# Fuse and B-projection products of a two-layer model block, as three fp32r products of hi and low parts

### Which function is being tuned?

```python
# layer 1: H = 512, S = 128, G = 6 orders
approx_up = hidden_states @ up_w.T
approx_out = approx_up @ local_approx_output.T
for idx in range(G):
    m = idx + 1
    dterm = jnp.exp(log_delta * m - discount_factor[idx])
    ...
    tmp = dterm * approx_up
    ...
    approx_out = approx_out + tmp @ fuse_weight[:, :, idx].T
return approx_out + ffn_out          # ffn_out: gated feed-forward "A", 1248 hidden
# layer 2: gated feed-forward "B" with LoRA, 1376 hidden
# layer 3: Mamba2, 8 groups, state 128
proj = hidden_states @ in_proj_w.T
gate, xBC, dt = jnp.split(proj, [INTER, INTER + CONV_DIM], axis=-1)
# xBC: causal convolution of 4 taps, silu, split into x (8192), Bm and Cm (8 groups x 128)
```

### What does the change do?

The four fuse tiles move from the whole ring into the split path: the order becomes fuse 0, the last A2 tile, fuse 1 to 3, then feed-forward B. ScalarE makes high parts of the seven Taylor terms (128 x 256 each), GpSimd the low parts, and each fuse product becomes three. For groups 1 to 7 the B half of the tile (128 x 512) is split too, high by ScalarE and low by VectorE, and its products become three; the C half stays plain. ScalarE's share of the weight splitting now ends with the first tile of B (B13, 0) where it was the second; the rest is VectorE's.

```diff
-FUSE_FROM = 3
-SPLIT = ("tay", "A13", "A2", "B13", "B2", "dt", "x", "gate")
+SPLIT = ("tay", "A13", "A2", "fuse", "B13", "B2", "dt", "x", "gate")
...
+        if kind == "A":
+            order.append(("fuse", 0, W))
         for p in range(first_last(tiles) // 2, (tiles + 1) // 2):
             order.append((kind + "2", p, W))
     ffn("A", A_TILES)
-    for m in range(4):
+    for m in range(1, 4):
         order.append(("fuse", m, W))
...
-        SPLIT_A_FROM, SPLIT_A_TO = SPLIT_RING, nth["B13", 1]
+        SPLIT_A_FROM, SPLIT_A_TO = SPLIT_RING, nth["B13", 0]
...
+            for m in range(ORDERS + 1):
+                g.wait_ge(S.term_hi_done, m + 1)
+                g.tensor_tensor(term_lo[:, m, :], term_of(m), f32(term_hi[:, m, :]), ALU.subtract).then_inc(S.term_lo_done, 1)
+            g.wait_ge(S.term_lo_done, ORDERS + 1)
             g.wait_ge(S.lora_hi, 4)
...
-            feed_forward("A", 0, A_TILES, nth["B13", 1], taylor)
+            feed_forward("A", 0, A_TILES, nth["fuse", 3], taylor)
             for _ in taylor:
                 pass
+            split_upto(nth["fuse", 3])
             v.wait_ge(S.fused, 1)
...
+            def b_low(g):
+                v.wait_ge(S.b_hi_done, g)
+                v.tensor_tensor(b_lo[:, :], wtile("bc", g)[:, 0:D], f32(b_hi[:, :]), ALU.subtract)\
+                 .then_inc(S.b_lo_done, 1)
...
                     x_tokens(q - 1)
+                    if q % 2 and q // 2 + 1 < GROUPS:
+                        b_low(q // 2 + 1)
...
+            def term_high(m):
+
+                a.wait_ge(*((S.tay_step, 2 * m + 3) if m else (S.up_copied, 1)))
+                a.activation(term_hi[:, m, :], term_of(m), ACT.Copy).then_inc(S.term_hi_done, 1)
+
+            def b_high(g):
+                wait_w(a, "bc", g)
+                if g >= 2:
+                    wait_used(a, "bc", g - 1)
+                a.activation(b_hi[:, :], wtile("bc", g)[:, 0:D], ACT.Copy).then_inc(S.b_hi_done, 1)
...
-                high_upto(min(nth["A13", m] + SPLIT_RING, nth["B13", 1]))
+                high_upto(min(nth["A13", m] + SPLIT_RING, nth["fuse", 3]))
+                if m >= 2 and m - 2 <= ORDERS:
+                    term_high(m - 2)
...
+            high_upto(nth["B13", 0])
...
-                    if m % 2 == 0:
-                        wait_w(pe, "fuse", m // 2)
-                    w = wtile("fuse", m // 2)[:, D * (m % 2):D * (m % 2 + 1)]
+                    w = parts("fuse", m // 2, slice(D * (m % 2), D * (m % 2 + 1)))
                     s = slice(P * t, P * (t + 1))
-                    mm = pe.matmul(bank[t][:, :], up_s[:, s] if m == 0 else term[:, m - 1, s], w, start=False, stop=m == ORDERS)
+                    pe.wait_ge(S.term_lo_done, m + 1)
+                    mm = three_products(pe, bank[t][:, :], (term_hi[:, m, s], term_lo[:, m, s]), w, False, m == ORDERS)
...
-                products(bank[3][:, 0:N], w[:, 0:D], slice(0, N))
+                if g:
+                    pe.wait_ge(S.b_lo_done, g)
+                    split_products(bank[3][:, 0:N], (b_hi[:, :], b_lo[:, :]))
+                else:
+                    products(bank[3][:, 0:N], w[:, 0:D], slice(0, N))
```

More of the change, by code:

```diff
@@ L130, in load_order @@
             first = -1 if split else at[key[:2]] - WHOLE_AHEAD
-            if key[0] == "fuse":
-                first = FUSE_FROM + 2 * key[1]
             freed = at[keys[last][:2]] if last >= 0 else first
@@ L167, in program @@
         fact = sb("fact", [P, ORDERS])
-        lora_left = sb("lora_left", [P, (KT + B_TILES) * LR])
-        a2_raw = lora_left[:, KT * LR:].rearrange("p (n r) -> p n r", r=LR)[:, :, 0:RANK]
+        b_hi, b_lo = (sb(n, [P, D], F32R) for n in ("b_hi", "b_lo"))
         bca, bcs = sb("bc_conv", [P, N + P]), sb("bc_silu", [P, 2, N + P])
@@ L186, in program @@
         E = (sb("decay", [P, HPH, P]), hid[:, :, :].rearrange("p a (b c) -> p (a b) c", b=2))
+        with ExitStack() as orders:
+            term_hi, term_lo = (orders.enter_context(nc.sbuf_tensor(n, [P, ORDERS + 1, N], F32R)) for n in
+                                ("term_hi", "term_lo"))
         xps, xdt, xD = (sb(n, [P, 2, HC]) for n in ("x_past", "x_dt", "x_skip"))
@@ L204, in program @@
                 lora_a = early.enter_context(nc.sbuf_tensor("lora_a", [P, KT, 3, LR], F32))
+                lora_left = early.enter_context(nc.sbuf_tensor("lora_left", [P, (KT + B_TILES) * LR], F32))
+                a2_raw = lora_left[:, KT * LR:].rearrange("p (n r) -> p n r", r=LR)[:, :, 0:RANK]
             q13, q2 = (layer.enter_context(nc.sbuf_tensor(n, shape, FP8)) for n, shape in (
@@ L221, in program @@
             x_turned xT_ready xh_done xl_done x_added stat var_ready std_ready rstd_ready normed
-            up_copied fact_done fused tay_step silu_done hid_done hid_hi_done hid_ready lora_hi lora_lo low_mm low_hi low_ready low2_mm low2_hi low2_ready acc_done
+            up_copied fact_done fused tay_step term_hi_done term_lo_done b_hi_done b_lo_done silu_done hid_done hid_hi_done hid_ready lora_hi lora_lo low_mm low_hi low_ready low2_mm low2_hi low2_ready acc_done
             ones_set dt_a dt_v dt_turned dt_t_done tap conv x_silu bc_tap bc_conv bc_silu cb_mm cb_done
@@ L295, in program, with term_of @@
         LORA_HALVES = (slice(0, B_TILES * P + D), slice(B_TILES * P + D, 2 * B_TILES * P + D))
+        def term_of(m):
+            return term[:, m - 1, :] if m else up_s[:, :]
         def hidden_of(m):
@@ L1098, in _ @@
                     high(k)
+                if q % 2 and q // 2 + 1 < GROUPS:
+                    b_high(q // 2 + 1)
                 if q == 0:
@@ L1324, in fuse_products @@
                 for m, t in pairs:
-                    if m % 2 == 0:
-                        wait_w(pe, "fuse", m // 2)
-                    w = wtile("fuse", m // 2)[:, D * (m % 2):D * (m % 2 + 1)]
+                    w = parts("fuse", m // 2, slice(D * (m % 2), D * (m % 2 + 1)))
                     s = slice(P * t, P * (t + 1))
-                    mm = pe.matmul(bank[t][:, :], up_s[:, s] if m == 0 else term[:, m - 1, s], w, start=False, stop=m == ORDERS)
+                    pe.wait_ge(S.term_lo_done, m + 1)
+                    mm = three_products(pe, bank[t][:, :], (term_hi[:, m, s], term_lo[:, m, s]), w, False, m == ORDERS)
                     if t and (m % 2 or m == ORDERS):
-                        mm.then_inc(S.w_used, 1)
+                        mm.then_inc(S.split_used, 1)
                     elif m == ORDERS:
@@ L1335, in fuse_first @@
             def fuse_first():
-                pe.wait_ge(S.tay_step, TAY_STEPS)
                 fuse_products([(m, t) for m in range(FUSE_TOGETHER) for t in range(2)])
@@ L1561, in _ @@
                     d_down(p - 2)
-TAY_STEPS = 4 + 2 * ORDERS - 1
 def _tiles13(gate, up, tiles):
```

### What does the profiler show before the change?

The page is one execution under the profiler, slowest core; times in us unless marked ns, Lnnn a source line. Parts: engine busy times, 40 slices in busy tenths (PEclk is TensorE's granted clock), DMA queues, the critical chain, the costliest instruction groups (busy, mean ns, idle before and its releaser), DMA issues.

```text
span 493.5 us, 8017 instructions; the slowest of 8 cores (477.8 to 493.5 us)
## 1 busy us (share of the span) xinstructions
PE 462.8 (94%) x2873; PEld 383.1 (78%) x2873; DVE 377.0 (76%) x689; ACT 347.1 (70%) x579; POOL 251.0 (51%) x143
## 2 busy tenths in 40 slices
PE   8989998999979999999999999989999989898894
PEld 7978756999779899988779779758788777563783
DVE  3577676757689869679869679768889899775595
ACT  1345755433467999999988997896876996749453
POOL 0010050000012669788978796685867884864180
PEclk9999999999999999999999999998999999899998
DMA  7788993999964485876888989879676786447000
GB/s 200 220 252 258 265 226 69 247 260 258 289 231 142 135 248 170 259 207 206 203 277 239 265 268 271 181 234 285 137 260 189 230 306 213 142 152 262 0 1 23
DMA packets 32679, 102.15 MB, mean 207 GB/s; under 512 B 3600, under 2 KB 3728, under 8 KB 32608
## 3 DMA queue, kind: packets, MB, share of 16 engines
q1 hardware_dynamic: 21168, 75.08, 47.4%
q10 hardware_dynamic: 11296, 25.89, 22.2%
q0 software_dynamic: 176, 0.67, 0.7%
HBM read 101.27 MB, written 0.26 MB: 206 GB/s over the span
## 4 chain that ended last, share of the span: by engine, by line
PE 33%; DVE 22%; ACT 17%; DMA 17%; issue 6%; POOL 4%; ACTq 1%; DVEq 0%; POOLq 0%
DMA raw_ring<-w_x 8%; PE bank L1456 6%; DMA raw_ring<-w_B 5%; ACT w_hi L912 5%; PE bank L83 5%; PE bank L85 5%; PE bank L84 5%; DVE w_lo L513 3%; DVE x_conv_and_silu L703 3%; POOL w_lo L415 3%; PE bank L1436 2%; PE bank L1329 2%; DVE ternary L653 2%; PE bank L1249 2%; ACT stream L936 2%
## 5 line engine op out<-in xcount | busy, mean ns | idle before, releaser
L415 POOL TENSOR_TENSOR w_lo<-raw_ring,w_hi 128x1024 fp32r<-128x1024 f32 x62 | 157.1, 2554 | 136.3 <-DVE w_hi L497 78.1
L83 PE MATMUL bank<-x_turned_hi,w_hi 128*128 128x256 f32 x436 | 125.5, 288 | 3.4 <-DVE x_turned_lo L557 1.8
L84 PE MATMUL bank<-x_turned_lo,w_hi 128*128 128x256 f32 x436 | 123.3, 283 | 0.0
L85 PE MATMUL bank<-x_turned_hi,w_lo 128*128 128x256 f32 x436 | 123.1, 282 | 0.0
L912 ACT ACTIVATE w_hi<-raw_ring 128x1024 fp32r<-128x1024 f32 x75 | 77.3, 1050 | 22.4 <-DMA raw_ring<-w_x 15.1
L703 DVE SCALAR_TENSOR_TENSOR x_conv_and_silu<-bank,par,x_conv_and_silu 128x255 f32<-128x255 f32 (+2 forms) x192 | 77.4, 471 | 17.4 <-ACT x_conv_and_silu L1049 17.2
L83 PEld LDWEIGHTS bank<-x_turned_hi,w_hi 128*128 128x128 f32 x436 | 83.3, 191 | 7.3 <-DVE x_turned_lo L557 2.6
L84 PEld LDWEIGHTS bank<-x_turned_lo,w_hi 128*128 128x128 f32 x436 | 83.4, 191 | 1.0 <-issue 0.2
L85 PEld LDWEIGHTS bank<-x_turned_hi,w_lo 128*128 128x128 f32 x436 | 83.4, 191 | 0.0
L1456 PE MATMUL bank<-whole_ring,y_turned 128*128 128x512 f32 x128 | 58.9, 605 | 0.7 <-DMA whole_ring<-w_out 0.7
L653 DVE SCALAR_TENSOR_TENSOR ternary<-stream,thr,above 128x1024 fp8e4<-128x1024 f32 x24 | 38.9, 1643 | 24.1 <-ACT above L950 24.0
(11 more groups left out here) (189 smaller groups left out, 963.0 us busy)
## 6 DMA issues: line engine op xcount, KB each, us to landing
stream<-w_D ACTq DMA_DIRECT2D x48, 512.0 KB, 6.6
raw_ring<-w_x SPq DMA_DIRECT2D x32, 512.0 KB, 5.2
raw_ring<-w_gate SPq DMA_DIRECT2D x32, 512.0 KB, 7.3
whole_ring<-w_out SPq DMA_DIRECT2D x32, 512.0 KB, 7.8
raw_ring<-w_B SPq DMA_DIRECT2D x17, 512.0 KB, 7.8
raw_ring<-w_A SPq DMA_DIRECT2D x15, 512.0 KB, 5.9
whole_ring<-w_bc SPq DMA_DIRECT2D x8, 512.0 KB, 8.1
whole_ring<-w_fuse SPq DMA_DIRECT2D x4, 512.0 KB, 7.3
```

What stands on the lines that cost most here:

```text
L83: pe.matmul(out, lh, rh, start=start, stop=False)
L84: pe.matmul(out, lh, rl, start=False, stop=False)
L85: return pe.matmul(out, ll, rh, start=False, stop=stop)
L415: g.tensor_tensor(split_tile(w_lo, *n), wtile(*n), f32(split_tile(w_hi, *n)), ALU.subtract)\
```

### How fast was the old version?

| what | value |
|---|---|
| time, median of 3 runs | 494.34 us (490.95 to 497.66) |
| profiled execution, its own time | 495.4 us |
| span of its slowest core | 493.5 us (cores 477.8 to 493.5) |
| TensorE matmul busy | 462.8 us, 94% |
| VectorE / ScalarE / GpSimd busy | 377.0 / 347.1 / 251.0 us |
| HBM read | 101.27 MB |
| chain that ended last | PE 33%, DVE 22%, ACT 17%, DMA 17% |

### What was predicted before the run?

The prediction took TensorE itself to be the limit in the fuse and the chain to run through it in the later scan. Gains of 3.9 us against losses of 8.5 us gave +4.6, so 499 us, range 489 to 506.

### Faster or slower?

The kernel now needs 12.2% more time.

The change makes the kernel slower: 555.02 us median (552.84 to 556.06) against 494.6 us (490.95 to 497.66), a ratio of 1.122 with a 95% interval of 1.114 to 1.130, or 60.4 us.

What follows compares the result with a forecast made beforehand.

Steps and rivals of the forecast that it cites:

- a term that was put at 1.5 us: Scan, early half-steps: TensorE waits for the B low part, which VectorE starts only after its token work; about 1.5 us lost.
- The gain in the scan: Later scan: B half as twelve fp32r steps takes 1.44 us instead of 1.74; 0.3 us a group, some 1.5 us saved.
- 2.4 us won: Fuse: fourteen products, each as three fp32r ones at 0.69 us instead of 0.86, fall from 12.0 to 9.7 us.
- 2.5 us of waits: Fuse: TensorE waits for tile splits made where VectorE's subtraction took 5.72 us instead of 1.22; 2.5 us lost.
- 4.5 us at the start of B: Start of feed-forward B: splits behind the normalization take 7.0 us against 3.8, fourth tile loaded late; 4.5 us lost.
- The other side: Fuse splits ready in time, feed-forward A running ahead: fuse's 2.4 and scan's 1.5 us stay, little lost at B; about 490 us.

### Why was the prediction wrong?

The prediction was 499 us, with 489 to 506, and it gave a loss of over 2% a chance of 0.15; the kernel takes 555.0. That it would be slower was right, but the loss comes mostly from a term that was put at 1.5 us. The step that failed is this term of the sum: that in the scan TensorE waits for the low part of B only in the early half-steps, some 1.5 us in all. It waits at all seven split groups, 4.5 to 8.2 us each and 39.1 us in all.

**The main cause.** The change makes TensorE wait for VectorE at a place where it had not needed it, and VectorE is some microseconds behind there. Before, the B products needed only a loaded tile and the turned tokens. Now they need a subtraction that stands in VectorE's queue behind the ternary work, the scaling of a group and the token products. Splitting the B half alone took 46.5 of the 60.4 us, with 37.2 us of such waits; making the same parts half a step earlier, with all the work kept, brought the kernel from 9.5% to 1.2% behind (0.3 to 2.1%), with 1.9 us of waits. The prediction saw the subtraction's place behind the token work, but put the wait at nothing in the later half-steps without a reason, and the early ones too cost 4.5 and 4.7 us. How far VectorE is behind could be read from the trace before (start us, us; TensorE's B and C products of one group, VectorE's first and last token product, GpSimd):

```profile
221.94 2.79 PE L1249 MATMUL bank<-x_turned,whole_ring 128*128 128x256 f32 x16
...
226.08 0.67 DVE L738 TENSOR_TENSOR x_past<-bank,past_t 128x512 f32<-128x512 f32 x1
...
227.28 0.67 DVE L741 TENSOR_TENSOR x_skip<-bank,par 128x512 f32<-128x512 f32 x1
...
224.54 7.50 POOL L415 TENSOR_TENSOR w_lo<-raw_ring,w_hi 128x1024 fp32r<-128x1024 f32 x3
```

TensorE began these products at 221.94 us, and VectorE's token products ended at 227.95. A subtraction behind them starts 6.0 us late, and GpSimd's three lie around it.

**The length of the subtraction.** The prediction gave it no time of its own. It took 2.30 us (median) where the change put it and 0.69 half a step earlier. In the late place GpSimd was at work: at the third group it ran three subtractions from 251.0 to 258.9 us, around VectorE's at 254.4. The Trainium skill, "SBUF — State Buffer", section "Who interferes with whom", says that a VectorE instruction with two inputs in SBUF contends with a GpSimd instruction that reads SBUF, and the trace agrees: 2.30 us beside GpSimd, and for a tile of 1,024 columns 6.3 us beside a GpSimd instruction of 7.28 and 1.23 without it.

**The clock.** The sum had no term for it. After a wait of 8.2 us the granted clock was 0.50, the 1.2 GHz level, and B and C products that took 2.63 us took 4.3. Up to the second product behind the C half, the seven groups lost 12.5 us by it; with the waits that makes 51.6, some 5 us more than the 46.7 that the scan lost, and where those come back was not followed. The Trainium skill, "TensorE: Matmul & The Clock Gate", section "What's actually happening", says that the gate follows how busy TensorE has been recently; the rows agree, 1.00 before the wait and 0.50 after it.

**The gain in the scan.** Three fp32r steps for a plain product were to save 0.3 us a group, and this term held wherever TensorE did not wait. With the parts made half a step earlier, it is 2.44 us from the end of the output products to the second product behind a group's C half, where it was 2.75 before. That is about 2 us over seven groups, against 39.1 us of waits. And where the waits were nearly gone the kernel was still 1% slower than before; what that 1% is stays open.

**The fuse and the start of B.** The sum gave them 2.4 us won, 2.5 us of waits and 4.5 us at the start of B, 4.6 us lost in all. With the fuse weights alone split the kernel took 13.3 us more, on the two dies that could be compared. The products themselves are sized right: six of them took 4.1 us at the full clock, 0.68 each where 0.69 had been taken. VectorE's splits for B are too: they run from 90.2 to 98.2 us, 8.0 us against 3.8, and 4.5 more had been taken. The wait for the fuse tile was 5.1 us, twice the 2.5, and behind it, from 72.3 to 77.4 us, TensorE worked at the low clock (0.52), 1.28 us a product instead of 0.69. What was missed is ScalarE's order: its copy of the first B tile waited 5.9 us for a load, ahead of the square root of the norm, and VectorE stood 4.3 us for that root. With GpSimd's subtraction on the LoRA weights moved behind the first half of the fuse the kernel was 1.9 us faster, and with ScalarE's copy of the first B tile moved as well it was 4.3 us slower than that, neither clear of the scatter. So of these 13 us only the sum is shown, not the share of each; the late loads of the fuse tiles, GpSimd's subtraction and ScalarE's order each seem to take over when another is moved.

**The other side.** The way to about 490 us, with the splits ready in time, did not come: in no kernel that splits the fuse weights were these splits ready in time, and with the B splits ready half a step earlier, all but the first in time, the kernel took 1% more than before.

### What carries over to other kernels?

Before an engine is made to wait for another, read from the trace how far the other one is behind at that very place, not only how long the new work takes; VectorE, 71% busy after the change and 76% before, was 4 to 8 us late at one point of every group. Put helper work where its result is ready before it is needed, a half-step ahead if there is room. A wait of TensorE can cost more than itself: after waits of 1.9, 5.1 and 8.2 us here the products behind it ran at a granted clock of 0.50 to 0.58. A gain of 0.31 us per group can't pay for such waits.

### What did the runs show that was not expected?

One GpSimd subtraction of 7.3 us, on only 32 partitions, held up a VectorE subtraction until about its own end: GpSimd's ran from 63.86 to 71.14 us, and VectorE's, on a fuse tile, from 65.91 to 72.2, 6.3 us instead of 1.23. With GpSimd's moved some 11 us later the same VectorE subtraction took 1.23 us, and another, on the LoRA weights, which met GpSimd's there, took 1.47 instead of 0.70.

A record can begin before its product does. The first fp32r product behind a plain one of 512 columns is recorded 0.03 us after that one's last record began, although that record's step is 0.43 us; so its step of 0.52 us is 0.40 of the product before it and 0.12 of its own, and a sum of steps that starts there counts too much.
